# Filler matrix products at TensorE's long waits in four attentions and two preparations

## The diff under test

A new helper `stay_warm(n)` issues n products of the bf16 identity (`identb`) and the causal mask spread to 512 columns, into a PSUM bank that nothing uses at that moment; nobody reads them. It is called ahead of the wait of each heads turn of L2F and of its later turns of a group, in the first and last keys turn of L3A, before L3A's units and after their first step, at the end of the units, and after the first two steps of the four attentions of 16 heads. Beside that, TensorE's turn of the second token group of L3F is one step later, and VectorE's first `tokens_low` comes before `norm_experts(1)`.

```diff
                 def between(t):
                     if t == 6:
                         norm_experts(0)
-                    if t == NU:
+                    if t == NU + 1:
+                        tokens_low(0)
                         norm_experts(1)
                     if t == NU + 2:
-                        tokens_low(0)
                         norm_experts(2)
                         tokens_low(1)
...
+            def stay_warm(n, bank=7):
+
+                for _ in range(n):
+                    pe.matmul(PS[:, bank, :], identb[:, :], causal[:, :].unsqueeze(1).to_broadcast([P, 8, S]), start=True, stop=True,
+                              skip_group_check=True)
+
             def project_l2f():
 
                 def heads_turn(u):
+                    stay_warm(8 if u == NU - 1 else 4)
                     pe.wait_ge(qkn_sb, u + 1)
...
                     if u % 2 == 0 and g + 1 < NG:
+                        if u > 0:
+                            stay_warm(4)
                         turn(L2F, g + 1, yf_tile, bank=4)
...
                 def keys_turn(u):
+                    wait(pe, z_kt, u)
+                    if u in (0, NU - 1):
+                        stay_warm(8, bank=5)
                     pe.wait_ge(z_kn, u + 1)
-                    wait(pe, z_kt, u)
...
+                stay_warm(2)
                 pe.wait_ge(z_kt, NU)
                 pe.wait_ge(z_qt, NG)
                 pe.wait_ge(z_v, NU)
                 def between(t):
+                    if t == 0:
+                        stay_warm(4)
                     if t == NU:
                         tokens_turn(0)
+                    if t == NU + 1:
                         tokens_turn(1)
+                    if t == NU + 2:
+                        stay_warm(9, bank=5)
...
                 def between(t):
+                    if t < 2:
+                        if k == L0A:
+                            pe.wait_ge(br_sb, 2)
+                        stay_warm(8 if t == 0 else 4)
                     if t == NPAIR + 1 and (k + 1 in FFN or k + 1 == L2F):
```

## The computation

```python
x = x + L0_xattn(layernorm(x), ctx, mask)        # L0A: 16 heads of 8
x = x + L0_ffn(layernorm(x))                     # L0F
x = x + L1_xattn(layernorm(x), ctx, ctx)         # L1A: 16 heads of 8, LoRA
x = x + L1_ffn(layernorm(x))                     # L1F
x = x + L2_xattn(ctx, ctx, layernorm(x), mask)   # L2A: 16 heads of 8
x = x + L2_ffn(layernorm(x))                     # L2F: causal self-attention, then L2M: four experts
x = x + L3_xattn(ctx, layernorm(x), mask)        # L3A: latents attend to context, 2 heads of 64
x = x + L3_ffn(layernorm(x))                     # L3F: h @ Wd summed over 8 experts, silu(x@Wg)*(x@Wu)

# within L2_ffn, preparation and attention of L2F
q = rms(heads(wq), qn_w); k = rms(heads(wk), kn_w); v = heads(wv)
attn = softmax(where(causal, q @ k.T * 8**-0.5, -inf))
# within L3_xattn, preparation and attention of L3A
kv = concat([layernorm(ctx) @ W_kv, ln @ W_kv], axis=1)
attn = softmax(where(mask, rmsnorm(q) @ rmsnorm(k).T, neg))
```

## The kernel as it stood

| What | Value |
|---|---|
| median of three runs | 940.7 us |
| profiled execution: its own time, its span | 947.41 us, 945.7 us |
| mean granted TensorE clock | 0.949 of full speed |
| busy: TensorE, VectorE, ScalarE | 816.0, 635.9, 519.2 us |
| chain that ended last: TensorE, VectorE, issue, ScalarE | 69%, 16%, 8%, 5% |
| granted clock in 50 to 55 us (L0A, first pairs) | 0.50 |
| granted clock in 310 to 315 us (L2A, first pairs) | 0.57 |
| granted clock in 405 to 415 us (L2F, first pairs) | 0.50 |
| granted clock in 635 to 655 us (L3A, units) | 0.50 |
| all waits of TensorE for the score subtraction (L1181) | 19.6 us in 32, longest 2.6 us |
| all waits of L2F's heads turn (L1430) for VectorE | 7.3 us in 5, longest 2.5 us |
| wait of L3F's first product for a low part (at 672.77 us) | 2.40 us |

### One profiled run, no edit

How to read it: one execution, slowest core, us unless ns; L and a number is a source line. 1 busy time by engine, 2 the same in 40 slices (tenths; PEclk the granted TensorE clock), 3 DMA queues, 4 the chain that set the end, 5 groups by cost and what they waited for, 6 DMA issues and landing times.

```text
span 945.7 us, 24462 instructions
## 1 busy us (share of the span) xinstructions
PE 816.0 (86%) x9544; PEld 577.0 (61%) x9544; DVE 635.9 (67%) x1618; ACT 519.2 (55%) x1122; POOL 178.7 (19%) x260
## 2 busy tenths in 40 slices
PE   2789877888898897679889999879799999999998
PEld 1456524564554565446545565546588888888886
DVE  3679846896335798869846453855676766667675
ACT  0366653774223676667645544566466666666664
POOL 4322224232113228322310030300100000000000
PEclk9979999999998899979979999976899999999999
DMA  7200002000001000000010000000000000000001
GB/s 271 90 3 3 3 1 90 3 4 2 1 1 45 3 4 3 1 2 4 4 62 0 1 1 1 1 17 2 1 18 25 25 25 25 25 25 24 18 25 45
DMA packets 8900, 21.37 MB, mean 23 GB/s; under 512 B 1731, under 2 KB 6084, under 8 KB 8422
## 3 DMA queue, kind: packets, MB, share of 16 engines
q1 hardware_dynamic: 7344, 16.28, 5.4%
q10 hardware_dynamic: 1462, 3.76, 1.0%
HBM read 18.98 MB, written 1.05 MB: 21 GB/s over the span
## 4 chain that ended last, share of the span: by engine, by line
PE 69%; DVE 16%; issue 8%; ACT 5%; DMA 1%; ACTq 0%; POOL 0%; DVEq 0%; POOLq 0%
PE PS L1821 9%; PE PS L1822 9%; PE PS L1823 9%; PE PS L1662 4%; PE PS L1813 3%; PE PS L1681 3%; DVE arena L1181 3%; PE PS L1793 3%; PE PS L1796 3%; PE PS L1692 2%; DVE mx L1176 2%; PE PS L1669 2%; PE PS L1593 2%; PE PS L1754 2%; PE PS L1701 2%
## 5 line engine op out<-in xcount | busy, mean ns | idle before, releaser
L1362 DVE TENSOR_TENSOR arena<-arena,PS 128x512 f32<-128x512 f32 x128 | 88.0, 688 | 78.3 <-ACT arena L828 50.6
L835 ACT ACTIVATE HH<-arena 128x512 fp32r<-128x512 f32 x128 | 81.1, 633 | 99.1 <-DVE arena L1362 99.1
L1821 PE MATMUL PS<-XH,EH 128*128 128x512 f32 x256 | 100.5, 393 | 4.5 <-DVE XL L982 4.5
L480 POOL TENSOR_TENSOR arena<-KT,hm 128x512 f32<-128x512 f32 x64 | 66.3, 1039 | 179.7 <-PE PS L1669 131.3
L1823 PE MATMUL PS<-XH,EL 128*128 128x512 f32 x256 | 100.1, 391 | 0.0
L1822 PE MATMUL PS<-XL,EH 128*128 128x512 f32 x256 | 100.1, 391 | 0.0
L1176 DVE TENSOR_REDUCE mx<-PS 128x16 f32<-128x1024 f32 x64 | 78.3, 1224 | 31.1 <-PE PS L1669 27.0
L591 ACT ACTIVATE arena<-PS,mx 128x64 f32<-128x64 f32 x256 | 59.3, 314 | 72.1 <-DVE mx L1176 72.1
L1353 DVE TENSOR_TENSOR HL<-arena,HH 128x512 fp32r<-128x512 f32 x128 | 87.6, 684 | 0.1
L828 ACT ACTIVATE arena<-PS 128x512 f32<-128x512 f32 x128 | 74.9, 585 | 3.5 <-PE PS L1823 3.0
L1681 PE MATMUL PS<-ident,arena 128*128 128x128 f32 x512 | 74.6, 291 | 1.8 <-ACT arena L604 1.0
(11 more groups left out here) (301 smaller groups left out, 1613.7 us busy)
## 6 DMA issues: line engine op xcount, KB each, us to landing
ctx<-ctx_T_dram SPq DMA_DIRECT2D x12, 512.0 KB, 3.7
EW<-experts_dram SPq DMA_DIRECT2D x32, 192.0 KB, 2.3
W<-pack_dram ACTq DMA_DIRECT2D x1, 2882.0 KB, 14.7
X<-x_dram SPq DMA_DIRECT2D x1, 1024.0 KB, 6.6
arena<-ctx_tok_dram SPq DMA_DIRECT2D x1, 1024.0 KB, 4.7
out_dram<-X SPq DMA_DIRECT2D x4, 256.0 KB, 2.5
W<-pack_dram SPq DMA_DIRECT2D x1, 536.0 KB, 4.0
arena<-mask_qk_dram ACTq DMA_DIRECT2D x1, 512.0 KB
```

Source lines behind the costliest of these rows:

```text
L835: act.activation(HH[:, g, :], Hf[:, g, :], ACT.Copy).then_inc(hh_sb, 1)
L1362: dve.tensor_tensor(Hf[:, g, :], sG[:, g % 2, :], PS[:, 2 + g % 2, :], ALU.mult).then_inc(hf_sb, 1)
L1821: pe.matmul(dst, wh, hi, start=start, stop=False)
```

## Timing with the edit

The edit saved 0.83% of the run time.

Timed side by side in 20 executions each, the changed kernel takes 933.01 us (928.41 to 941.79) and the kernel before 941.72 us (938.18 to 947.60). The ratio is 0.9917, with a 95% interval of 0.9892 to 0.9941: faster by 0.8%, about 8 us (8.7 us between the medians), half of the 16 us that were forecast. Executions of one and the same kernel differ here with their mean granted clock, and that scatter belongs to the result: the changed kernel's run from 928.41 us at 0.991 to 941.79 us at 0.970; ratios leave out executions more than 1.5% above the fastest of their kernel, in this comparison none.

The account below looks back on a forecast made before the run. TensorE was taken to set the pace, at half clock after long waits. Savings in L3A (8 to 9 us), L0A, L1A, L2A, L2F and L3F's start sum to about 17 us, less 1 us for fillers: 925 us, range 916 to 934.

Parts of the forecast that it names:

- the first pairs: In the 16-head attentions, fillers inside the second pair's wait should hold the clock; L0A's second to fourth scores fall about 2 us.
- The terms forecast for this part: Savings from fillers in the 16-head attentions: L0A about 2 us, L1A 0.5, L2A 1.5, L2F 3.5 with its last heads turn.
- The cost of the fillers that stand in waits: Fillers that outlast their wait were to cost 1 us in all, taken off the summed savings.
- the start of L3F: A 2.40 us wait and the cold products behind it shrink, saving 1 to 2 us; VectorE's splitting of the tokens remains.
- The term of L3A: About six units or pieces of units at half clock, 1.45 us saved on each, giving 8 to 9 us.
- the clock should hold: With eight fillers (about 1.8 us) in 2.5 us waits and four (about 0.9 us) near 1 us, no clock fall.
- L2A: Attention whose first wait is followed by products at half clock; fillers there were estimated to save 1.5 us.

## Looking back

### Why the prediction was half right

The main cause of the gain is the granted clock. Fillers put into TensorE's long waits kept it at 2.4 GHz where it had fallen to 1.2 GHz (0.50 before and 1.00 after, in L0A's first pairs and in L3A's units of the profiled pair). The median of the executions' mean clocks rose from 0.958 to 0.984, and the time fell from 941.7 to 933.0 us, a ratio of 0.9917 (0.9892 to 0.9941). The forecast was 925 us, so a gain of 16 us, where about 8 us came.

- **That the first pairs stay at full clock was right.** Before, the second pair's scores waited 2.53 us for VectorE's subtraction and the next products ran at half clock; with eight fillers 0.69 us of the wait is left, and the second to the fourth scores of L0A take 7.23 us instead of 9.42 us, close to the 2 us forecast. With the fillers of the 16-head attentions and of L2F's preparation alone the kernel took 935.0 us, a ratio of 0.9946 (0.9910 to 0.9982), so 5.1 us. The terms forecast for this part add up to 7.5 us less 1 us of cost, which lies inside the interval.
- **That this part came right in sum was partly luck.** From the first to the last scores of an attention, the mean of three traces without these fillers against eight with them, L0A became 3.7 us shorter (58.8 to 59.2 us without, 54.9 to 56.2 us with), L1A 0.7, L2A 0.3 and L2F 2.1 us, and L2F's preparation 0.9 us longer. Forecast were 2, 0.5, 1.5 and 3.5 us. In L0A later steps of the pipeline became shorter too, not only the first.
- **The cost of the fillers that stand in waits was sized well.** L2F's preparation took 33.0 instead of 32.1 us, and L3A's took 0.2 to 0.5 us more; forecast was 1 us in all. The nine at the end of L3A's units are not in this (see the start of L3F below).
- **The term of L3A was mis-sized; this is the step that failed.** The forecast took 8 to 9 us for the units (about six of them at half clock, 1.45 us saved on each) and 1 to 2 us for the start of L3F. With the fillers and the new order there alone the kernel took 940.55 us, a ratio of 0.9960 (0.9925 to 0.9995): 3.8 us, and at most 7 us. Between the medians of all executions it was 0.7 us, and on top of the other fillers 2.1 us (935.00 to 932.92 us).
- **The main cause of the shortfall: the terms were read from one costly execution, and their sum was taken off the median.** The profiled execution took 947.41 us at a mean clock of 0.949, 6.7 us above the median of 940.7 us that the sum was taken from. Within the profiled pair the forecast nearly came true: 947.41 to 931.54 us, 15.9 us less; the second pair of traces gives 17.1 us (948.02 to 930.92 us). The medians of the comparison are 8.7 us apart; of the other 7.2 us of the profiled pair, 5.7 us are the execution before above its median of 941.72 us, and 1.5 us the one after below its 933.01 us. What the clock costs differs between executions: with L3A as before, the stretch from its units to L3F took 43.1, 46.4 and 39.4 us in three traces. That the loss in L3A is smaller in a usual execution is not shown beyond these three, two of which are of costly executions. Of the profiled pair's 15.9 us, 1.0 us came before any filler and 4.1 us between L1A's and L2A's scores, where another execution of the same changed kernel took 141.8 us instead of 137.9 us: part of that is chance.
- **The clock did not hold in every execution.** That the clock should hold with the fillers in place was true of L3A's units in five of six traces with the fillers of the change there, and the stretch from the units to L3F took 36.3 or 36.4 us. In the sixth the fillers ahead of the units and after their first step ran at full clock and the clock fell inside the units nevertheless, at about 622 us, stayed at 0.50 for 13.5 us, and the stretch took 40.6 us.
- **From L3A's units to L3F the profiled pair gained 6.8 us,** less than the 8 to 9 us of the forecast although a unit fell even further than assumed (from 4.95 to 3.10 us, not 3.50 us). Up to the last scores it is 7.6 us: only three of the seven steps between units' scores had the full 4.95 us, and saved 1.86 us each; the other four saved 2.0 us together.
- **The start of L3F gave next to nothing.** The 2.40 us wait of its first product went away with the new order. But the turn of the second token group then stood 3.11 instead of 1.59 us for VectorE, the products right behind that wait ran at half clock in all six traces with the change there (1.13 to 1.23 us for the output's eight instead of 0.71 us), and nine fillers took 2.71 us ahead of a product whose operands were ready. From the last scores of L3A to L3F's first down product (the first that uses its products' results) it was 25.9 us before and 25.6 us after: 0.3 us, where 1 to 2 us had been forecast.
- **L2A gave almost nothing.** From its scores to L2F's preparation it is 66.8, 66.4 and 66.5 us without its fillers and 66.4, 66.2 and 66.6 us with them, although its first pairs were at full clock. 1.5 us had been forecast, which is near the 1.4 us that its first three steps lost in the one execution read; in the two other traces without fillers they lost 0.7 to 0.8 us.

The Trainium skill, page "TensorE: Matmul & The Clock Gate", section "What's actually happening", says that the chip's watch on activity runs free of the kernel's start, so that the same kernel has more or fewer products at the low clock from run to run; the traces agree in that the same stretch of the same kernel took 43.1 and 46.4 us, but no run shows that this is the reason. The same section puts the penalty of the ramp, the products at the low clock until it rises, below 1% of a typical kernel's time. That figure does not cover this kernel, whose clock falls many times in one execution: the executions of the unchanged kernel alone reach from 932.87 us at a mean clock of 0.967 to 950.14 us at 0.944, 1.9%.

What stays open: in L3A the fillers and the new order were only run together, and the nine fillers at the end of the units were never left out alone, so what each is worth there is not shown. Open is also where the changed kernel loses its time in the 9 of 30 executions at a mean clock of 0.973 or less. With two or four fillers in every step of L3A's units it was 1 of 24, which points to L3A but was not seen in a trace; and the one execution above 936 us that was traced, at 0.984, had L3A's units at full clock and lost most of its time in stretches without fillers.

### What to carry to other kernels

Where TensorE waits a few microseconds for another engine and its next products then run at half clock, a few idle products inside the wait can cost little and keep them fast. What this pays has to be measured place by place: the same fillers gave 3.7 us in L0A and 0.3 us in L2A, which is built alike. Check for each group of fillers that there is still a wait for it to fill; nine here stood where a reordering had taken the wait away. Before a sum is taken off a median, compare the profiled execution's own time and clock with it: a gain read from an execution 6.7 us above the median was here nearly twice what the medians showed. Time such a change in many executions, since one pair of profiles also shows where the clock happened to fall: 15.9 us here, against 8.7 us between the medians.

### What the runs showed of the hardware that was not expected

- TensorE working without a pause did not bring the clock back at once: before the change it was busy 20.00 of 20.00 us in L3A's units, from 635 to 655 us, at 0.50 throughout.
- The clock fell without a long wait ahead of it: in a second trace of the changed kernel the longest idle time of the 10 us before the fall was 1.34 us, and TensorE had been busy 3.99 of the last 5.00 us.
- The time of an execution follows its mean clock closely, in both kernels: 932.87 us at 0.967 to 950.14 us at 0.944 before, 928.28 us at 0.989 to 942.49 us at 0.970 after. A straight line through 68 executions before and one through 33 after give 6.4 and 6.1 us for 0.01 of clock. Between the kernels less came back: the median clock rose by 0.026 (0.958 to 0.984) and the time fell by 8 to 9 us, about 3 us for 0.01. Why is not shown; in L0A's first pairs TensorE still waits 0.5 to 0.7 us a step for VectorE at full clock.
